# A flamingo block on one core: the expert list made in two parts, and 16 expert blocks woven into the end of attention

## Chip, core and metric

The kernel runs on one core of a Trainium2 chip. The metric is the device time of one execution in microseconds. Times inside an execution are counted from the start of the profiled span.

## What is computed

`x` and `ctx_1024` are 128 sequences of 64 rows of 128 columns (8192 tokens). Cut to what matters:

```python
x = x + tanh(g_xattn) * attention(layernorm(x), ctx, ctx)      # 16 heads of 8, rotary turn on q and k
def ffn(x):                                                    # 8 experts, each token uses 2
    logits = xt @ gate_w.T + gate_b
    top_v, top_i = top_k(logits, 2)
    h0 = xt @ w0[e].T + b0[e];  h1 = xt @ w1[e].T + b1[e]      # 128 -> 256
    out_e = (h0 * silu(h1)) @ w2[e].T + b2[e]                  # 256 -> 128
    return sum(softmax(top_v) * out_e for the two experts)
x = x + tanh(g_ffn) * ffn(layernorm(x))
```

## The kernel before

**Attention stage.** The tokens are 64 tiles of 128 rows. `steps` runs one software pipeline on all engines: in step s, tile s+3 has its first norm, tile s-6 its scores, s-9 its output projection, s-12 its gate, and tile s-18 is scattered. Steps are unrolled at both ends; the middle is a loop of laps of 8 steps. Every four tiles a group is ranked: DVE finds both experts of each row and, with products of PE, the row's place in its expert's region (`PLACE`, L1024 to L1070); POOL works out the two routing weights (L859 to L866) and sends each tile's rows into `rows_by_expert` with two indirect DMAs (L812). `routed` is a ring of 8: ACT writes tile t there (L729) only when the scatter of tile t-8 has landed. The last eight steps (74 to 81) have little else than gate, ranking and scatters of the last tiles.

**The list.** When all tiles are ranked DVE makes the list of 136 blocks (L1075 to L1117): each expert's rows are cut into blocks of 128, and a word for each block holds the first row, the expert, and whether the expert differs from that of the block eight before. SP then fills the last block of each region with pads (L442, 8 DMAs), waits until every scatter and pad has landed (L445 to L449), and starts the blocks.

**Block stage.** `block_steps` runs 136 blocks and 3 steps of drain. In step k: PE turns the rows of block k (L644), makes the result of block k-3 (L653) and the hidden products of k-1 (L667); ACT copies the turned rows (L752), computes silu (L760) and the weighted result `yw` (L766); DVE copies index and weight (L1127, L1128), which needs the result scatter of block k-8 landed, multiplies (L1137) and adds the bias (L1146); POOL scatters each result (L885). SP loads, for every block in order, its rows (L457, when the index and weight of the block eight before are copied) and its expert's weights (L460, when the result of the block eight before has its bias; only if the word says so). At a lap's start it reads 8 words into registers. `rows` and `wall` are rings of 8.

**Final stage.** When all results have landed, SP reads them back in 16 chunks, DVE adds the two of each token, POOL adds them to x, SP stores.

In the listing below, each engine's program is one function; the order of its instructions is the order of its queue.

## Time and profile before

| | us |
|---|---|
| median of 3 runs (lowest, highest) | 670.05 (669.30, 670.76) |
| profiled execution, its own time | 670.23 |
| its span, from first to last instruction | 668.4 |
| PE busy | 546.5 (82%) |
| DVE busy | 492.6 (74%) |
| POOL busy | 449.9 (67%) |
| ACT busy | 441.7 (66%) |
| moved by DMA | 86.11 MB |

PE is TensorE, DVE VectorE, ACT ScalarE, POOL GpSimd, SP SyncE; SPq and the like are an engine's queue, where it issues DMAs. Busy shares are averages over stages with different limits: attention from the start to about 370 us, the end of routing to about 411, blocks to about 624, the final stage to 668.4.

### The profile page before, as it was taken

The numbers are of one execution on the slowest core, as the hardware profiler recorded it, in microseconds if no ns is written. First come the engines' busy times: TensorE is split into PE (matmuls) and PEld (weight loads), VectorE is DVE, ScalarE is ACT, GpSimd is POOL, SyncE is SP. The second block draws the span as 40 slices with busy tenths as digits, with TensorE's granted clock in tenths as the row PEclk, the third lists the DMA queues.
The fourth block names the chain that finished last, engine by engine and source line by source line (L and its number), as shares of the span: only waits on it lengthen the run. The fifth ranks groups of instructions, "written<-read, shape, count | busy, mean of one in ns | idle before, by whom it ended". The sixth has DMA issues, their size and how long they took to land.

```text
span 668.4 us, 23340 instructions
## 1 busy us (share of the span) xinstructions
PE 546.5 (82%) x6379; PEld 448.3 (67%) x6379; DVE 492.6 (74%) x1863; ACT 441.7 (66%) x1215; POOL 449.9 (67%) x643
## 2 busy tenths in 40 slices
PE   1789999999999999999999301999999999999300
PEld 0456777677677777777766201988999999999300
DVE  6478999999999999999998360555666566656332
ACT  1477888888888888888888200666777677776200
POOL 5542457887888888788887764456666666657465
PEclk9899999999999999999999555899999999999755
DMA  3221212323213232121111023897348837589399
GB/s 100 66 66 51 70 51 64 90 64 84 71 61 86 64 86 66 57 75 55 47 41 41 32 64 99 273 318 255 91 116 292 292 93 223 175 289 306 134 326 316
DMA packets 81050, 86.11 MB, mean 129 GB/s; under 512 B 15932, under 2 KB 65503, under 8 KB 81008
## 3 DMA queue, kind: packets, MB, share of 16 engines
q1 hardware_dynamic: 72304, 68.59, 33.9%
q0 software_dynamic: 8448, 16.93, 7.2%
q8 instruction: 21, 0.34, 0.2%
q14 instruction: 21, 0.17, 0.1%
q10 hardware_dynamic: 256, 0.07, 0.1%
HBM read 92.80 MB, written 25.91 MB: 178 GB/s over the span
## 4 chain that ended last, share of the span: by engine, by line
PE 47%; issue 11%; POOL 10%; DMA 10%; DVE 10%; SPq 7%; ACT 3%; ACTq 1%; DVEq 1%; POOLq 0%
PE ps L667 14%; PE ps L653 7%; PE ps L535 5%; PE ps L595 5%; POOL rows_by_expert L812 4%; PE ps L521 4%; DMA k_bd<-results_by_slot 3%; PE ps L579 3%; DMA rows<-rows_by_expert 3%; DMA rows_by_expert<-routed,place_i 2%; SPq L406 2%; DVE peak L982 2%; PE ps L644 2%; PE ps L568 2%; POOL rstd L832 1%
## 5 line engine op out<-in xcount | busy, mean ns | idle before, releaser
L885 POOL DMA_INDIRECT results_by_slot<-yw,home_i x136 | 133.7, 983 | 84.2 <-DVE home_i L1127 66.9
L812 POOL DMA_INDIRECT rows_by_expert<-routed,place_i x128 | 126.9, 992 | 36.9 <-issue 33.2
L667 PE MATMUL ps<-rows_t,wall 128*128 128x128 f32 x1088 | 145.5, 277 | 0.0
L667 PEld LDWEIGHTS ps<-rows_t,wall 128*128 128x128 f32 x1088 | 134.3, 194 | 0.0
L1137 DVE SCALAR_TENSOR_TENSOR act_t<-ps,wall,silu 128x128 f32<-128x128 f32 x272 | 82.9, 346 | 69.6 <-ACT silu L760 65.2
L760 ACT ACTIVATE silu<-ps,wall 128x128 f32<-128x128 f32 x272 | 85.2, 364 | 55.0 <-PE ps L667 54.9
L535 PEld LDWEIGHTS ps<-ident,probs 128*128 128x128 f32 x512 | 54.6, 141 | 56.3 <-issue 37.5
L698 ACT COPY probs_t<-ps 128x512 f32<-128x512 f32 x128 | 68.9, 589 | 30.6 <-PE ps L535 30.5
L653 PE MATMUL ps<-wall,act_t 128*128 128x128 f32 x544 | 84.1, 277 | 1.4 <-DVE act_t L1137 1.4
L982 DVE TENSOR_REDUCE peak<-ps 128x16 f32<-128x1024 f32 x64 | 77.6, 1213 | 5.4 <-PE ps L521 5.2
L989 DVE TENSOR_TENSOR probs<-ps,peak 128x1024 f32<-128x1024 f32 x64 | 78.4, 1224 | 0.2
L521 PE MATMUL ps<-k_bd,q_rot 64*64 64x512 f32 x512 | 70.6, 621 | 9.2 <-DMA k_bd<-k_rot 4.5
L595 PE MATMUL ps<-turned,kq_by_dim 128*128 128x256 f32 x256 | 73.1, 409 | 2.1 <-ACT turned L702 1.4
L736 ACT ACTIVATE probs<-probs 128x512 f32<-128x512 f32 x128 | 72.9, 617 | 0.7 <-DVE probs L989 0.4
L653 PEld LDWEIGHTS ps<-wall,act_t 128*128 128x128 f32 x544 | 71.9, 192 | 2.1 <-DVE act_t L1137 1.8
L535 PE MATMUL ps<-ident,probs 128*128 128x128 f32 x512 | 70.3, 280 | 3.6 <-ACT probs L736 3.4
L644 PE MATMUL ps<-ident,rows 128*128 128x128 f32 x136 | 38.6, 284 | 30.5 <-DMA rows<-rows_by_expert 30.3
L752 ACT COPY rows_t<-ps 128x128 f32<-128x128 f32 x136 | 35.8, 263 | 31.9 <-PE ps L644 31.8
L766 ACT ACTIVATE yw<-y_sb,weight 128x128 f32<-128x128 f32 x136 | 54.3, 399 | 2.0 <-DVE y_sb L1146 2.0
L702 ACT COPY turned<-ps 128x512 f32<-128x512 f32 x75 | 45.1, 601 | 13.4 <-PE ps L549 9.7
L595 PEld LDWEIGHTS ps<-turned,kq_by_dim 128*128 128x128 f32 x256 | 44.0, 191 | 12.2 <-issue 1.4
L961 DVE TENSOR_TENSOR rope_mul<-ps,by_dim 128x512 f32<-128x512 f32 x64 | 44.1, 689 | 10.4 <-PE ps L595 8.3
(135 smaller groups left out, 1056.9 us busy)
## 6 DMA issues: line engine op xcount, KB each, us to landing
wall<-weights_by_expert SPq DMA_DIRECT2D x136, 450.0 KB
rows<-rows_by_expert SPq DMA_DIRECT2D x136, 65.0 KB
k_bd<-results_by_slot SPq DMA_DIRECT2D x16, 512.0 KB, 5.0
x_sb<-in_x SPq DMA_DIRECT2D x64, 64.0 KB, 2.3
ctx_in<-in_ctx SPq DMA_DIRECT2D x64, 64.0 KB
k_bd<-k_rot SPq DMA_DIRECT2D x256, 16.0 KB
out<-x_sb SPq DMA_DIRECT2D x16, 256.0 KB, 4.4
results_by_slot<-yw,home_i POOLq DMA_INDIRECT x136
```

Of the source, the lines that this page charges most:

```text
L521: last = nc.tensor.matmul(score_ps[64 * b:64 * b + 64, u, :], q_rot[rows_u, n, 2 * h + b, :], k_bd[rows_u, n, :, P * h + 64 * b:P * h + 64 ...
L535: last = nc.tensor.transpose(pt_ps[:, u, j * P:(j + 1) * P], probs[:, r, u, 2 * j:2 * j + 2, :].rearrange("p h k -> p (h k)"), ident[:])
L595: last = nc.tensor.matmul(proj_ps[:, 256 * turn:256 * turn + 256], w[:, turn, :], turned[:, r:r + 2, src, :], start=True, stop=True)
L653: last = nc.tensor.matmul(ps[:, 6 + r, 0:D], act_t[:, r, c, :], wall[:, q, 2 * H + c * D:2 * H + (c + 1) * D], start=(c == 0), stop=(c == 1))
L667: last = nc.tensor.matmul(ps[:, 2 * r + w, c * P:(c + 1) * P], wall[:, q, w * H + c * P:w * H + (c + 1) * P], rows_t[:, r, :], start=True, ...
L736: nc.scalar.activation(v, v, ACT.Exp, scale=SCALE).then_inc(exp_done, 1)
L760: nc.scalar.activation(silu[:, r, c, :], ps[:, 2 * r + 1, c * P:(c + 1) * P], ACT.Silu, bias=wall[:, (k - HIDDEN) % 8, WALL - 2 + c:WALL - ...
L812: nc.gpsimd.indirect_dma_start(out=rows_dram, out_offset=bass.IndirectOffsetOnAxis(ap=place_i[:, r, slot:slot + 1], axis=0), in_=routed[:, ...
L885: nc.gpsimd.indirect_dma_start(out=result_dram, out_offset=bass.IndirectOffsetOnAxis(ap=home_i[:, r, :], axis=0), in_=yw[:, r, :], in_offs ...
L982: nc.vector.tensor_reduce(peak[:, r], v, AX.X, ALU.max).then_inc(peak_done, 1)
L989: nc.vector.tensor_tensor(probs[:, r], v, peak[:, r].unsqueeze(3).to_broadcast([P, 2, 8, S]), ALU.subtract).then_inc(shifted, 1)
L1137: last = nc.vector.scalar_tensor_tensor(act_t[:, r, c, :], ps[:, 2 * r, c * P:(c + 1) * P], wall[:, (k - GLU) % 8, WALL - 4 + c:WALL - 3 + c],
```

## The change

The list is made in two parts. The first is made in step 61, in the middle of the last attention steps, from the first 48 tiles: it takes only blocks that are full by then, 88 of them. The second, made when all tiles are ranked, takes what is left of every expert, 48 blocks; the number of blocks stays 136. A part's words now lie in one column, one block to a partition, and go to SP through `block_words` in DRAM. The first eight blocks of each part load their weights whatever they are, and the comparison with the block eight before looks only within its part.

SP sends and fetches the first words after the last keys are placed, loads the weights and rows of blocks 0 to 7, and then stays in the loads of blocks. The 8 pad DMAs stand ahead of laps 3 and 4, the second words are sent ahead of lap 5 and fetched behind it, and the wait for all scatters and pads stands ahead of lap 11.

Block steps 0 to 15 are issued two at a time behind each of the last eight attention steps, on PE, ACT, DVE and POOL. They use one PSUM bank for turned rows and one for results, so each waits for the block before. DVE makes the second list behind step 15, ahead of the loop over the other laps.

```diff
+EARLY_TILES = 48
+EARLY = 88
...
+WOVEN = 2
...
     for k in range(FIRST, LAP + SCATTER):
         step(T // LAP - 1, k)
+        if k >= LAP + SCATTER - 8:
+            for n in range(2 * (k - LAP - SCATTER + 8), 2 * (k - LAP - SCATTER + 9)):
+                block_step(n // 8, n % 8)
 def block_steps(engine, lap):
-    lap(0, 8)
-    with engine.Fori(1, BLOCKS // 8) as ii:
+    with engine.Fori(WOVEN, BLOCKS // 8) as ii:
         lap(ii, 8)
     lap(BLOCKS // 8, BLOCK_DRAIN)
...
+def rows_bank(ii, k):
+    return 4 if woven(ii) else 4 + k % 2
+def result_bank(ii, r):
+    return 5 if woven(ii) else 6 + r
...
-            sp.wait_ge(pad_ready, 1)
-            for quad in (0, 4):
-                for at in listed(mybir.EngineType.SP, pad_i, quad, 4, (E - 1) * REGION + TOKENS):
-                    sp.dma_start(rows_dram[bass.ds(at, P), :], pad_rows[:]).then_inc(pads, 16)
...
+                sp.wait_ge(list_ready, part + 1)
+                sp.dma_start(words_dram[first:first + count, :], blk_word[0:count, part:part + 1]).then_inc(words_in, 16)
+            def fetch_words(part, first, count):
+                sp.wait_ge(words_in, 32 * part + 16)
+                sp.dma_start(blk_words[:, first:first + count],
+                             words_dram[first:first + count, :].rearrange("b a -> a b")).then_inc(words_in, 16)
...
-            load_blocks(0, False)
-            with sp.Fori(1, BLOCKS // 8) as lap:
+            send_words(0, 0, EARLY)
+            fetch_words(0, 0, EARLY)
+            sp.wait_ge(words_in, 32)
+            sp.wait_ge(w_in2, 48 * E + 16)
+            first = listed(mybir.EngineType.SP, blk_words, 0, 8, 16 * E * REGION + 15,
+                           "the list is made from counts of rows on the chip, 128 to a block, clamped to the last expert")
+            for k in range(8):
+                sp.dma_start(wall[:, k, :], wall_dram[bass.ds(first[k] // 2 % 8 * P, P), :]).then_inc(wall_in[k], 16)
+            for q in range(8):
+                sp.wait_ge(scat[q], 32 * ((EARLY_TILES - 1 - q) // 8 + 1))
+            for k in range(8):
+                sp.dma_start(rows[:, k, :], rows_dram[bass.ds(first[k] // 16, P), :]).then_inc(r_in[k], 16)
+            def load_pads(quad):
+                for at in listed(mybir.EngineType.SP, pad_i, quad, 4, (E - 1) * REGION + TOKENS,
+                                 "each is a region's start plus the number of rows in it, at most one per token"):
+                    sp.dma_start(rows_dram[bass.ds(at, P), :], pad_rows[:]).then_inc(pads, 16)
+            for lap in range(1, WOVEN + 1):
+                load_blocks(lap, True)
+            sp.wait_ge(pad_ready, 1)
+            load_pads(0)
+            load_blocks(WOVEN + 1, True)
+            load_pads(4)
+            load_blocks(WOVEN + 2, True)
+            send_words(1, EARLY, BLOCKS - EARLY)
+            load_blocks(WOVEN + 3, True)
+            fetch_words(1, EARLY, BLOCKS - EARLY)
+            with sp.Fori(WOVEN + 4, EARLY // 8) as lap:
+                load_blocks(lap, True)
+            sp.wait_ge(words_in, 64)
+            for q in scat:
+                sp.wait_ge(q, 32 * T // 8)
+            sp.wait_ge(pads, 16 * (E + 1))
+            with sp.Fori(EARLY // 8, BLOCKS // 8) as lap:
                 load_blocks(lap, True)
...
-                    if block_runs(ii, k, ROWS_T + 2):
-                        pe.wait_ge(rt_ready, j - 1)
-                    nc.tensor.transpose(ps[:, 4 + k % 2, 0:P], rows[:, k, 0:D], ident[:]).then_inc(rt_done, 1)
+                    if block_runs(ii, k, ROWS_T + 1):
+                        pe.wait_ge(rt_ready, j)
+                    else:
+                        pe.wait_ge(mixed_ready, T)
+                        pe.wait_ge(v_ready, T)
+                    nc.tensor.transpose(ps[:, rows_bank(ii, k), 0:P], rows[:, k, 0:D], ident[:]).then_inc(rt_done, 1)
                 if block_runs(ii, k, RESULT):
                     j = block(ii, k, RESULT)
                     r = (k - RESULT) % 2
                     q = (k - RESULT) % 8
                     pe.wait_ge(act_done, j + 1)
-                    if block_runs(ii, k, RESULT + 2):
+                    if block_runs(ii, k, RESULT + 1) and woven(ii):
+                        pe.wait_ge(yb_done, j)
+                    elif block_runs(ii, k, RESULT + 2):
                         pe.wait_ge(yb_done, j - 1)
...
                     if block_runs(ii, k, HIDDEN + 2):
                         pe.wait_ge(act_done, j - 1)
+                    elif block_runs(ii, k, HIDDEN) and j == 0:
+                        pe.wait_ge(pt_ready, 2 * T)
+                        pe.wait_ge(shifted, T)
...
+            def count_blocks(n, edges, counts):
+                nc.vector.tensor_tensor(fill[:], base[:], bases[:], ALU.subtract).then_inc(lst, 1)
+                dve.wait_ge(lst, n + 1)
+                nc.vector.tensor_tensor(over[:], fill[:].unsqueeze(2).to_broadcast([P, E, T]),
+                                        edges[:].unsqueeze(1).to_broadcast([P, E, T]), ALU.is_gt).then_inc(lst, 1)
+                dve.wait_ge(lst, n + 2)
+                nc.vector.tensor_reduce(counts[:], over[:], AX.X, ALU.add).then_inc(lst, 1)
+                dve.wait_ge(lst, n + 3)
+                return n + 3
+            def list_words(n, counts, weights, first, part):
+                src, dst = counts, ends
+                for hop in (1, 2, 4):
+                    nc.vector.tensor_copy(dst[:, 0:hop], src[:, 0:hop]).then_inc(lst, 1)
+                    nc.vector.tensor_tensor(dst[:, hop:E], src[:, hop:E], src[:, 0:E - hop], ALU.add).then_inc(lst, 1)
+                    n += 2
+                    dve.wait_ge(lst, n)
+                    src, dst = dst, ends_b if dst is ends else ends
+                for back in range(2):
+                    nc.vector.tensor_scalar(passed[:, back, :], src[:], blk_at[:, back:back + 1], None,
+                                            ALU.is_le).then_inc(lst, 1)
+                if part == 0:
+                    nc.vector.tensor_tensor(start_e[:], src[:], counts[:], ALU.subtract).then_inc(lst, 1)
+                    n += 1
+                n += 2
+                dve.wait_ge(lst, n)
+                nc.vector.tensor_reduce(blk_e[:], passed[:], AX.X, ALU.add).then_inc(lst, 1)
+                nc.vector.tensor_tensor(passed_n[:], passed[:, 0, :], weights[:], ALU.mult).then_inc(lst, 1)
+                dve.wait_ge(lst, n + 2)
+                nc.vector.tensor_reduce(blk_before[:], passed_n[:], AX.X, ALU.add).then_inc(lst, 1)
+                nc.vector.tensor_scalar(blk_live[:], blk_e[:, 0:1], float(E), float(P), ALU.is_lt, ALU.mult).then_inc(lst, 1)
+                nc.vector.tensor_scalar(blk_em[:], blk_e[:], float(E - 1), None, ALU.min).then_inc(lst, 1)
+                dve.wait_ge(lst, n + 5)
+                if first is None:
+                    nc.vector.tensor_tensor(blk_rel[:], blk_at[:, 0:1], blk_before[:], ALU.subtract).then_inc(lst, 1)
+                else:
+                    nc.vector.scalar_tensor_tensor(blk_rel[:], blk_at[:, 0:1], first, blk_before[:],
+                                                   ALU.add, ALU.subtract).then_inc(lst, 1)
+                nc.vector.tensor_tensor(blk_new[:], blk_em[:, 0:1], blk_em[:, 1:2], ALU.not_equal).then_inc(lst, 1)
+                dve.wait_ge(lst, n + 7)
+                nc.vector.tensor_tensor(blk_row[:], blk_rel[:], blk_live[:], ALU.mult).then_inc(lst, 1)
+                nc.vector.tensor_tensor(blk_new[:], blk_new[:], lap_first[:], ALU.max).then_inc(lst, 1)
+                dve.wait_ge(lst, n + 9)
+                nc.vector.scalar_tensor_tensor(blk_row[:], blk_e[:, 0:1], float(REGION), blk_row[:],
+                                               ALU.mult, ALU.add).then_inc(lst, 1)
+                nc.vector.scalar_tensor_tensor(blk_code[:], blk_em[:, 0:1], 2.0, blk_new[:],
+                                               ALU.mult, ALU.add).then_inc(lst, 1)
+                dve.wait_ge(lst, n + 11)
+                nc.vector.scalar_tensor_tensor(blk_word[:, part:part + 1], blk_row[:], 16.0, blk_code[:],
+                                               ALU.mult, ALU.add).then_inc(list_ready, 1)
+                return n + 11
...
+                    if isinstance(ii, int) and 4 * g + 4 == EARLY_TILES:
+                        dve.wait_ge(base_s, g + 1)
+                        list_words(count_blocks(0, marks_full, full), full, full, None, 0)
...
+            steps(dve, step, block_step)
+            dve.wait_ge(base_s, T // 4)
+            nc.vector.tensor_copy(pad_i[:], base[:]).then_inc(pad_ready, 1)
+            n = count_blocks(lst_early, marks, blocks_of)
+            nc.vector.tensor_scalar(taken[:], start_e[:], -1.0, float(EARLY), ALU.mult, ALU.add).then_inc(lst, 1)
+            dve.wait_ge(lst, n + 1)
+            nc.vector.scalar_tensor_tensor(taken[:], taken[:], 0.0, full[:], ALU.max, ALU.min).then_inc(lst, 1)
+            dve.wait_ge(lst, n + 2)
+            nc.vector.tensor_tensor(left[:], blocks_of[:], taken[:], ALU.subtract).then_inc(lst, 1)
+            dve.wait_ge(lst, n + 3)
+            nc.vector.tensor_tensor(weight_e[:, 0:E - 1], left[:, 0:E - 1], taken[:, 1:E], ALU.subtract).then_inc(lst, 1)
+            nc.vector.tensor_copy(weight_e[:, E - 1:E], left[:, E - 1:E]).then_inc(lst, 1)
+            dve.wait_ge(lst, n + 5)
+            nc.vector.tensor_tensor(weight_e[:], weight_e[:], taken[:], ALU.add).then_inc(lst, 1)
+            list_words(n + 6, left, weight_e, taken[:, 0:1], 1)
```

## Rows read from the trace of the kernel before

**Rows 1.** Windows: busy us and count by engine, granted clock, DMA share, GB/s

```profile
370.00:380.00 10.00, 3.60 (x22) 2.50 (x20) 3.71 (x26) 2.77 (x6) 7.63 (x13) 0.55 0.10 33
...
400.00:410.00 10.00, 0.00 (x0) 0.00 (x0) 0.00 (x0) 0.00 (x0) 7.55 (x8) 0.50 0.14 47
...
500.00:600.00 100.00, 99.08 (x883) 98.50 (x883) 64.33 (x338) 72.65 (x272) 65.14 (x67) 1.00 0.70 226
```

**Rows 2.** Timeline, POOL, last tiles (start, duration, what, idle before and releaser)

```profile
385.33 1.04 POOL L812 DMA_INDIRECT rows_by_expert<-routed,place_i  x1 [0.82 <-POOL routed L866]
...
396.04 0.96 POOL L812 DMA_INDIRECT rows_by_expert<-routed,place_i  x1 [0.30 <-issue]
...
399.79 1.04 POOL L812 DMA_INDIRECT rows_by_expert<-routed,place_i  x1 [0.82 <-POOL routed L866]
...
408.72 0.96 POOL L812 DMA_INDIRECT rows_by_expert<-routed,place_i  x1 [0.30 <-issue]
```

**Rows 3.** Timeline, the first expert blocks

```profile
416.49 1.91 PE L667 MATMUL ps<-rows_t,wall 128*128 128x128 f32 x8
...
421.98 1.12 PE L667 MATMUL ps<-rows_t,wall 128*128 128x128 f32 x8
...
424.48 0.99 POOL L885 DMA_INDIRECT results_by_slot<-yw,home_i  x1 [14.80 <-DVE home_i L1127]
```

**Rows 4.** Timeline, PE, two blocks of the steady stage, and its last

```profile
591.05 0.27 PE L644 MATMUL ps<-ident,rows 128*128 128x128 f32 x1
...
592.50 0.27 PE L644 MATMUL ps<-ident,rows 128*128 128x128 f32 x1
...
623.62 0.71 PE L653 MATMUL ps<-wall,act_t 128*128 128x128 f32 x4 [0.52 <-DVE act_t L1137]
```

**Rows 5.** Timeline, SP queue: pads, and weight issues (0.33 us when they load)

```profile
391.52 5.44 SPq L442 DMA_DIRECT2D rows_by_expert<-pad_rows  x8
...
423.12 0.34 SPq L460 DMA_DIRECT2D wall<-weights_by_expert  x1
...
463.23 0.08 SPq L460 DMA_DIRECT2D wall<-weights_by_expert  x1
...
474.31 0.08 SPq L460 DMA_DIRECT2D wall<-weights_by_expert  x1
...
497.51 0.33 SPq L460 DMA_DIRECT2D wall<-weights_by_expert  x1
...
510.48 0.08 SPq L460 DMA_DIRECT2D wall<-weights_by_expert  x1
...
615.89 0.08 SPq L460 DMA_DIRECT2D wall<-weights_by_expert  x1
```

**Rows 6.** Waits of SP's queue over the whole span

```profile
SPq L460 <- DVE y_sb L1146: 6.9, 28, 0.4
```

**Rows 7.** Timeline, DVE and POOL behind the ranking of tiles 44 to 47

```profile
327.47 0.69 DVE L961 TENSOR_TENSOR rope_mul<-ps,by_dim 128x512 f32<-128x512 f32 x1
...
329.20 0.73 POOL L851 TENSOR_TENSOR q_part<-rope_mul,qb_tab 128x256 f32<-128x256 f32 x1
```

**Rows 8.** Timeline, DVE, parts of the old list

```profile
389.63 0.15 DVE L1077 TENSOR_TENSOR fill<-base,bases 128x8 f32<-128x8 f32 x1
...
391.48 0.15 DVE L1091 COPY ends_b<-ends 128x1 f32<-128x1 f32 x1
...
392.35 1.29 DVE L1097 TENSOR_TENSOR passed<-blk_iota,ends_b 128x1088 f32<-128x1088 f32 x1
```

**Rows 9.** Timeline, ACT, where it waited for the landing of a row scatter

```profile
383.99 0.60 ACT L729 ACTIVATE routed<-x_sb,shift,rstd 128x256 f32<-128x256 f32 x1 [2.48 <-DMA rows_by_expert<-routed,place_i]
```

**Rows 10.** Windows of the block stage, as in the first group

```profile
480.00:490.00 10.00, 10.00 (x92) 10.00 (x91) 6.44 (x36) 7.44 (x28) 6.73 (x8) 1.00 0.31 88
...
490.00:540.00 50.00, 49.08 (x437) 48.61 (x436) 31.98 (x169) 35.70 (x134) 32.69 (x34) 1.00 0.72 234
...
500.00:510.00 10.00, 10.00 (x92) 10.00 (x92) 6.44 (x36) 7.36 (x29) 6.73 (x8) 1.00 0.99 336
```

More of the change, by code:

```diff
@@ L39 @@
 NOWHERE = 2 * TOKENS
+EARLY_TILES = 48
+EARLY = 88
+assert EARLY_TILES % 4 == 0 and EARLY % 8 == 0
+assert EARLY * P + E * (P - 1) < 2 * EARLY_TILES * P + P
 NORM1, XN, TURN, VALUE, SCORE, PROB, BACK, WO, XN2, GATE, TOP, SCATTER = -3, 0, 1, 3, 6, 7, 8, 9, 11, 12, 13, 18
@@ L73, in groups, with steps @@
     return (k - lag) % 4 == 0 and runs(ii, k, lag)
-def steps(engine, step):
+def steps(engine, step, block_step):
     for k in range(NORM1, FILL):
@@ L97, in block, with woven @@
     return 8 * ii + (k - lag)
+def woven(ii):
+    return isinstance(ii, int) and ii < WOVEN
+def rows_bank(ii, k):
+    return 4 if woven(ii) else 4 + k % 2
+def result_bank(ii, r):
+    return 5 if woven(ii) else 6 + r
 def block_runs(ii, k, lag):
@@ L634, in step @@
                     last.then_inc(misc_done, 1)
-            steps(pe, step)
             def block_step(ii, k):
@@ L674, in lap @@
                     block_step(ii, k)
+            steps(pe, step, block_step)
             block_steps(pe, lap)
@@ L741, in step @@
                     nc.scalar.activation(odds[:], gap[:], ACT.Exp).then_inc(odds_s, 1)
-            steps(act, step)
             def block_step(ii, k):
@@ L751, in block_step @@
                         act.wait_ge(h0_done, j - 1)
[L752 removed]
+                    nc.scalar.copy(rows_t[:, k % 2, :], ps[:, rows_bank(ii, k), 0:P]).then_inc(rt_ready, 1)
                 if block_runs(ii, k, HIDDEN):
@@ L771, in lap @@
                     block_step(ii, k)
+            steps(act, step, block_step)
             block_steps(act, lap)
@@ L873, in step @@
                     norms(ii, k)
-            steps(pool, step)
             def block_step(ii, k):
@@ L892, in lap @@
                     block_step(ii, k)
+            steps(pool, step, block_step)
             block_steps(pool, lap)
@@ L1070, in step @@
                     nc.vector.tensor_copy(place_i[:, tiles, :], place_f[:]).then_inc(place_i_s, 1)
-            steps(dve, step)
-            dve.wait_ge(base_s, T // 4)
-            nc.vector.tensor_copy(pad_i[:], base[:]).then_inc(pad_ready, 1)
-            nc.vector.tensor_tensor(fill[:], base[:], bases[:], ALU.subtract).then_inc(lst, 1)
-            dve.wait_ge(lst, 1)
-            nc.vector.tensor_tensor(over[:], fill[:].unsqueeze(2).to_broadcast([P, E, T]),
-                                    marks[:].unsqueeze(1).to_broadcast([P, E, T]), ALU.is_gt).then_inc(lst, 1)
@@ L1082, in _ @@
-            dve.wait_ge(lst, 2)
-            nc.vector.tensor_reduce(blocks_of[:], over[:], AX.X, ALU.add).then_inc(lst, 1)
-            dve.wait_ge(lst, 3)
-            nc.vector.tensor_copy(ends[:], blocks_of[:]).then_inc(lst, 1)
-            dve.wait_ge(lst, 4)
-            n = 4
-            src, dst = ends, ends_b
-            for hop in (1, 2, 4):
-                nc.vector.tensor_copy(dst[:, 0:hop], src[:, 0:hop]).then_inc(lst, 1)
-                nc.vector.tensor_tensor(dst[:, hop:E], src[:, hop:E], src[:, 0:E - hop], ALU.add).then_inc(lst, 1)
-                n += 2
-                dve.wait_ge(lst, n)
-                src, dst = dst, src
```

81 lines of the change are left out of this document (35 added, 46 removed).

## Prediction, made before the changed kernel ran

> **What bounds the kernel now.** I read the page's own slices first and then the windows by stage. Between 20 and 355 us every engine is nearly full; from 410 to 624 us the expert blocks run; between them lies a trough. In [rows 1] the reader is to see it: at 370 to 380 us PE is 36% busy at about half clock (granted 0.55), at 400 to 410 us PE, DVE and ACT do nothing, and POOL alone is 76% busy. The chain of waits says the same: followed back from the first blocks it runs on POOL from scatter to scatter through the whole trough and into the attention stage, with two detours over a row scatter that ACT needs landed before it reuses a slot eight tiles later. POOL issues one indirect scatter every 1.27 us [rows 2] (0.96 busy, 0.30 idle before it), 16 of them for the last eight tiles; the last starts at 408.72 us and the chain gives it 2.29 us to land. Only then does SP load the first block, and POOL sends the first block's result at 424.48 us [rows 3]. This trough is what the change aims at.
>
> The second reading is the block stage. PE is 99% busy [rows 1], one block every 1.45 us [rows 4], so PE looks like the bound. But SP issues two transfers per block in program order. Between the same point of two successive laps of 8 blocks it takes 11.08 us when no weights are loaded and 12.97 us when all eight are [rows 5], so a weight load costs SP 0.236 us more, and PE's eight blocks take 11.60 us. SP is thus slower than PE in laps that load weights and 0.5 us faster in laps that don't. Check on the whole: 16 laps with 56 loads give 16 x 11.08 + 56 x 0.236 = 190.5 us; SP took 192.8 (from the weight issue of block 7 at 423.12 to that of block 135 at 615.89, [rows 5]), and in all that time waited only 6.9 us at its weight issue [rows 6]. Whoever adds work to SP in this stage moves the end.
>
> **How many weight loads.** A block loads its 450 KB of weights only if the block eight earlier had another expert. The reference's inputs fix the routing; counted with the reference, the experts end with 11, 10, 35, 12, 28, 20, 11 and 4 blocks (131 of 136), and min(8, blocks) per expert, the clamped blocks at the end counted with the last, gives 64 loads. The short and long issues on SP's queue show just these runs. After 48 tiles the full blocks are 8, 7, 25, 8, 21, 14, 8, 2. The first list takes 88 of them (8, 7, 25, 8, 21, 14, 5, 0) and needs 8+7+8+8+8+8+5 = 52 loads; the second list goes through all experts again (3, 3, 10, 4, 7, 6, 6 and the rest), and 45 of its 48 blocks load. So 97 loads in place of 64: two lists cost 33 loads that one list does not.
>
> **Term 1, the first list on DVE.** It stands in the attention step that ranks tiles 44 to 47. DVE goes on to the next step's rotary product at 327.47 with no idle time before it [rows 7]. Cost: fill, compare and reduce over 128x512 as in the old list, 389.63 to 391.48 less 0.21 for a copy that goes = 1.64 us [rows 8]; three hops 391.48 to 392.35 = 0.87; then seven dependent stages on 8 columns or fewer, each taken at the 0.27 of a hop, 1.9: 4.4 us together. POOL's q_part needs that product (ready 328.16, POOL starts 329.20), so 1.0 us is slack and POOL is late by 3.4 us; from there POOL's chain has almost no gap. I take +3.5; bounds 0 (DVE loses its norm work after this step and catches up) and +4.4.
>
> **Term 2, weights early.** SP is free after 351.5 us, so list words, 8 weight loads and 8 row loads go out at about 352 to 367 us; 8 x 0.59 MB is some 13 us of the DMA engines. They meet the scatters whose landing ACT waits for [rows 9]. Data is there long before block 0 needs it. Bounds: nothing, since few landings fall into that time, and +2.5, one more wait like ACT's 2.48 [rows 9]; I take +1.
>
> **Term 3, the woven stage.** The first woven step that matters starts with POOL's scatter at 385.33 us. POOL does the two tiles as before, to 391.7. Block 0 cannot start before ACT's 383.99 + 0.60 [rows 9], because ACT's block steps stand behind it. From there at half clock: copy 0.3, hidden 1.9, the last tile's transpose and gate 1.7, hidden 1.9, transposes 1.0, result 1.0, silu and weighting 1.4 and gaps: about 9.8 us, result 0 at 394.5 (durations of the first blocks, [rows 3], where the same hidden product takes 1.91 at half clock and 1.12 once it is full). POOL waits 2.8 us for it. Up to result 7 it then issues 8 results and 8 row scatters, 16 x 1.28 = 20.5, and the routing weights (397.0 to 399.79, 2.5 more than a normal gap [rows 2]): 417.5. DVE's step for block 15 waits until result 7 has landed: 419.5. Then 1.0 for that step, then the **second list**, which is in nobody's shadow: 0.1 + 1.64 + five stages 1.2 + 0.87 + 1.9 = 5.7 us. POOL covers it with results 8 to 12, PE does not. Three more block steps at between 1.45 and 2.9 us (half clock), taken at 6.0, give the y of block 15 at 432.2 us; with terms 1 and 2, 436.7.
>
> **Term 4, SP from there.** SP's lap for blocks 16 to 23 waits for exactly that y. After it come 14 laps with 29 + 45 loads: 14 x 11.08 + 74 x 0.236 = 172.6 us; the pads, 5.44 [rows 5] and two register loads of 0.5, formerly free under the scatters, 6.4; words out and in 1.0. Sum 180.0. The 48 blocks of the second list must also pass the DMA engines. A block without weights costs 0.31 x 10 / 6.9 = 0.45 us of all 16 engines; in 490 to 540 us, 0.72 x 50 = 36 us for 34.5 blocks and 16 loads, so 1.28 per load [rows 10]. 45 x 1.28 + 48 x 0.45 = 79.2 against SP's 6 x 11.08 + 45 x 0.236 = 77.1. Both are above PE's 69.6; the DMA adds 2.1. Last weight issue: 436.7 + 182.1 = 618.8. Before, PE ended 8.4 us after it (615.89 [rows 5] to 624.3 [rows 4]). So PE ends at 627.2 instead of 624.3, the last 44.1 us are untouched, the span is 671.3, the profiled time 1.83 more, 673.1. The profiled run (670.23) stood 0.2 above the median of three; I say 673.0.
>
> Beside this: in the window 500 to 510 us the engines moved 336 GB/s at share 0.99 [rows 10]. The Trainium skill (DMA: Bandwidth & Descriptors, Specifications) gives about 358 GB/s as the limit of HBM for one core. The second list moves 45 x 461 + 48 x 132 KB = 27.1 MB; by the row's rate that is 80.6 us, by the page's 75.6, which would lie below SP's 77.1 and take the DMA's 2.1 us out of the sum, leaving SP.
>
> So the change starts blocks some 25 us earlier (near 389 in place of 414 us), but they run at POOL's pace (two per four scatters, 5.1 us, not 2.9), and what is left of the lead is eaten by list stalls, pads on SP, 33 loads and a second list bound by transfers.
>
> **Rivals.** (a) *PE sets the pace after all* (faster). The 99% speak for it; the laps of 12.97 against 11.60 speak against it, but SP has up to 8 blocks of ring lead and the loads may hide in it. Then 120 block steps x 1.45 = 174.0 follow 436.7: PE ends at 610.7, time 656.6. It decides where a lap that loads takes SP under 11.6 us. (b) *The woven stage is PE's, not POOL's* (slower). PE would be 57% busy, and with gaps its clock is at half below 370 us [rows 1]; two blocks then cost 5.8 plus the single-bank handshakes, some 7 us against POOL's 5.1, over four pairs +7.6: 680.7. Against it: some 7 us of nearly steady work brought the full clock back at 421 us [rows 3]. (c) *The attention stage absorbs terms 1 and 2* (no change to slightly faster): 4.5 less, 668.5. For it: DVE's norm work ends there; against: POOL's gapless chain.
>
> **How the numbers follow.** Forecast 0.45 (its own range 669.5 to 677.5), (a) 0.18, (b) 0.17, (c) 0.20. A change of 0.2% (1.3 us) is about what a measurement of this kernel can tell from none. Faster: (a) and half of (c), 0.26; same: a third of (c) and the forecast's lower edge, 0.16; slower 0.58. The range takes (b)'s price with some spread, and between (c) and (a) goes as far as 0.08 are left out: 660 to 682.
>
> **What would show it.** Right: SP's weight issues number 97 long ones; after about block 40 PE waits for rows or weights and its busy share in the block stage falls from 99% to near 93%; laps of the second list take 13 us or more, DMA share near 1; the scatter of result 0 near 398 us and of result 12 near 433 us; DVE's second list 5 to 6 us with PE idle in it; POOL's q_part after the first list 3 to 4 us late. Wrong: if second-list laps take 11.6 us, (a) holds; if the woven pairs take 7 us with POOL idle, (b); if the last row scatter's place shows no delay at 330 us, (c).

## The result, and the profile after

The changed kernel is slower: 675.93 us, median of four runs (675.01 to 676.66), against 669.79 us for the kernel before (four runs, 669.3 to 670.76). The ratio is 1.0089 with the interval [1.0069, 1.0109]. The forecast was 673.0. The profiled execution took 675.01 us around a span of 673.3 us; that span is 4.9 us longer than the one before, and the forecast had 671.3.

The windows by stage come first, as for the kernel before (us of the window, then busy us and count of PE, PEld, DVE, ACT and POOL, then granted clock, DMA share, GB/s):

```profile
358.00:360.00 2.00, 1.94 (x46) 1.30 (x41) 1.62 (x6) 1.07 (x3) 1.22 (x3) 1.00 0.00 0
362.00:364.00 2.00, 0.00 (x0) 0.00 (x0) 1.87 (x7) 0.00 (x0) 1.52 (x2) 0.83 0.20 67
370.00:380.00 10.00, 8.21 (x131) 5.93 (x123) 6.70 (x33) 7.44 (x16) 5.69 (x11) 0.99 1.00 362
400.00:410.00 10.00, 8.68 (x62) 8.29 (x62) 5.18 (x32) 7.10 (x19) 5.71 (x7) 0.79 0.47 144
...
500.00:510.00 10.00, 10.00 (x92) 10.00 (x91) 6.27 (x35) 7.48 (x28) 6.69 (x7) 1.00 0.33 93
540.00:620.00 80.00, 76.87 (x634) 72.42 (x633) 47.35 (x242) 53.21 (x196) 47.08 (x49) 1.00 0.99 344
```

The trough of [rows 1] is gone: at 400 to 410 us PE works 8.68 of 10 us, where it did nothing. The end of the block stage is new: from 540 to 620 us the transfers run at share 0.99 and 344 GB/s, and PE is 96% busy. And there is a hole that nobody had forecast: at 362 to 364 us PE and ACT do nothing. From 358 to 360 us the DMA engines moved nothing, but that alone says little: in the kernel before they moved nothing from 362 to 364 us either, and PE was 90% busy.

The timeline of POOL and ACT around that hole (start, duration, what, and the idle time before it with what ended it):

```profile
327.84 0.45 POOL L945 TENSOR_TENSOR x_sb<-x_sb,alike 128x128 f32<-128x128 f32 x1
331.60 0.72 POOL L925 TENSOR_TENSOR q_part<-rope_mul,qb_tab 128x256 f32<-128x256 f32 x1 [3.31 <-DVE rope_mul L1092]
...
341.79 0.73 POOL L925 TENSOR_TENSOR q_part<-rope_mul,qb_tab 128x256 f32<-128x256 f32 x1 [0.81 <-DVE rope_mul L1092]
...
346.68 0.20 POOL L902 TENSOR_TENSOR neg_mean<-mv,minus_one 128x4 f32<-128x4 f32 x1 [1.28 <-DVE mv L1190]
...
363.44 0.96 POOL L886 DMA_INDIRECT rows_by_expert<-routed,place_i  x1 [0.30 <-issue]
372.08 0.19 POOL L902 TENSOR_TENSOR neg_mean<-mv,minus_one 128x4 f32<-128x4 f32 x1 [7.68 <-DVE mv L1190]
```

```profile
365.70 0.60 ACT L801 ACTIVATE routed<-x_sb,shift,rstd 128x256 f32<-128x256 f32 x1 [6.58 <-DMA rows_by_expert<-routed,place_i]
```

The first pair answers to [rows 7]: the first list holds POOL's q_part up by 3.31 us. The next two lines are waits for DVE of 0.81 and 1.28 us that the kernel before doesn't have: DVE is still behind. The last line and ACT's are the hole. ACT waits 6.58 us for a row scatter to land (its longest such wait before was the 2.48 of [rows 9]), PE waits for ACT, DVE for PE, and POOL, with 0.9 us idle at this same step before, now waits 7.68. The chain of waits (start, duration, piece) gives the scatter's own time:

```profile
354.80 1.03 POOL rows_by_expert L886
355.83 0.30 issue
356.14 9.48 DMA rows_by_expert<-routed,place_i
...
365.70 0.60 ACT routed L801
```

In the kernel before, the row scatters of 320 to 380 us land in 2.3 to 4.0 us, median 2.5; this one took 9.48. What was issued just then stands on SP's queue:

```profile
355.13 0.58 SPq L467 DMA_DIRECT2D rows_by_expert<-pad_rows  x1
355.75 0.43 SPq L469 DMA_DIRECT2D weights_by_expert<-b_cols  x1
356.23 0.61 SPq L474 DMA_DIRECT2D block_words<-blk_word  x1
364.51 0.23 SPq L479 DMA_DIRECT2D blk_words<-block_words  x1
368.21 5.39 SPq L501 DMA_DIRECT2D wall<-weights_by_expert  x8
...
440.92 0.10 SPq L491 DMA_DIRECT2D wall<-weights_by_expert  x1
441.56 1.94 SPq L510 DMA_DIRECT2D rows_by_expert<-pad_rows  x4
...
569.46 0.33 SPq L491 DMA_DIRECT2D wall<-weights_by_expert  x1
...
582.59 0.33 SPq L491 DMA_DIRECT2D wall<-weights_by_expert  x1
...
619.64 0.08 SPq L491 DMA_DIRECT2D wall<-weights_by_expert  x1
```

The 88 list words go out at 356.23 us, SP can fetch them only at 364.51 (it waits some 7.6 us for the first transfer), and the eight weight loads, which I had suspected, start at 368.21, after the hole. The lower lines answer to [rows 5]: block 23's weight issue, which waits for the y of block 15, the pads behind it, a lap of the second list that takes 13.13 us (all eight blocks load), and the last issue. From block 23's issue on 74 of SP's weight issues are long, as forecast; the bytes moved rose from 86.11 to 101.37 MB, which is 33 loads of 461 KB.

Between hole and laps lies the woven stage. POOL's scatters of tile 56 and of results 0, 6, 7 and 12, to be held against [rows 2] and [rows 3]; then DVE: its wait in the step ahead of the second list, the list's first and last operation, and the y of block 15; then PE behind the list:

```profile
396.64 1.03 POOL L886 DMA_INDIRECT rows_by_expert<-routed,place_i  x1 [0.82 <-POOL routed L940]
...
405.76 0.99 POOL L958 DMA_INDIRECT results_by_slot<-yw,home_i  x1 [2.71 <-issue]
...
423.47 0.99 POOL L958 DMA_INDIRECT results_by_slot<-yw,home_i  x1 [0.30 <-issue]
...
427.30 0.99 POOL L958 DMA_INDIRECT results_by_slot<-yw,home_i  x1 [0.31 <-issue]
...
439.15 1.00 POOL L958 DMA_INDIRECT results_by_slot<-yw,home_i  x1 [0.30 <-issue]
```

```profile
428.26 0.15 DVE L1213 CAST home_i<-rows 128x1 int32<-128x1 f32 x1 [0.94 <-DMA results_by_slot<-yw,home_i]
...
429.15 0.44 DVE L1244 CAST pad_i<-base 128x8 int32<-128x8 f32 x1
...
434.71 0.16 DVE L1075 SCALAR_TENSOR_TENSOR blk_word<-blk_row,blk_code 128x1 int32<-128x1 f32 x1
...
440.12 0.29 DVE L1232 TENSOR_TENSOR y_sb<-ps,wall 128x128 f32<-128x128 f32 x1 [0.28 <-PE ps L721]
```

```profile
436.09 1.22 PE L721 MATMUL ps<-wall,act_t 128*128 128x128 f32 x4 [5.22 <-DVE act_t L1223]
437.10 1.91 PE L738 MATMUL ps<-rows_t,wall 128*128 128x128 f32 x8
...
627.73 0.71 PE L721 MATMUL ps<-wall,act_t 128*128 128x128 f32 x4 [0.27 <-DVE act_t L1223]
```

Tile 56's scatter is 11.3 us later than in [rows 2]; the first list and the hole account for it, as the second table below shows. POOL waits 2.71 us for result 0, and from there, apart from one gap for the routing weights, two results and two row scatters follow each other every 5.1 to 5.4 us. The list takes 5.7 us and PE stands 5.22 us behind it. Last, the waits of SP's queue in the laps (442 to 625 us), as [rows 6]: total, times, longest.

```profile
SPq L491 <- DVE y_sb L1232: 5.4, 21, 0.3
```

SP almost never waits for an engine there; it and its transfers set the pace.

| piece of the span, us | forecast | measured | difference |
|---|---|---|---|
| start to SP's weight issue for block 23 | 436.7 | 440.9 | +4.2 |
| from there to the last weight issue | 182.1 | 178.7 | -3.4 |
| to PE's last matmul | 8.4 | 8.8 | +0.4 |
| to the end of the span | 44.1 | 44.9 | +0.8 |
| span | 671.3 | 673.3 | +2.0 |

So the total is near partly by luck: errors of both signs nearly cancel. The first needs a cause. POOL's neg_mean steps, one every four tiles, say where the lateness arises. Ahead of the first list the changed kernel stands 0.9 us earlier, though it does the same work up to there. The kernel before with one transfer added at 350 us (below) stands 0.8 us earlier at this step too, so this is spread between executions, and the last column takes it out:

| POOL's neg_mean | before | after | late, 0.9 added |
|---|---|---|---|
| ahead of the first list | 321.66 | 320.77 | 0 |
| behind it | 332.82 | 335.33 | 3.4 |
| next | 342.02 | 346.68 | 5.6 |
| next | 352.52 | 357.12 | 5.5 |
| behind the hole | 360.72 | 372.08 | 12.3 |
| next two | 370.54, 377.84 | 381.87, 389.17 | 12.2 |

The list costs 5.5 us, the hole 6.7, and nothing else adds to it.

### The profile page after: what moved, and what is told of

It is laid out like the page before. It is cut to its first block, busy times and chain, and to the rows that moved or that the text cites. A ratio compares the mean times of both kernels' runs of the same rounds, so it can differ in the third digit from the quotient of the medians.

```text
span 673.3 us, 23174 instructions
## 1 busy us (share of the span) xinstructions
PE 560.7 (83%) x6379; PEld 457.4 (68%) x6379; DVE 494.6 (73%) x1895; ACT 445.5 (66%) x1217; POOL 448.2 (67%) x644
## 2 busy tenths in 40 slices
DMA packets 85974, 101.37 MB, mean 151 GB/s; under 512 B 16627, under 2 KB 66198, under 8 KB 85927
## 4 chain that ended last, share of the span: by engine, by line
PE 44%; DVE 15%; DMA 12%; issue 11%; SPq 8%; POOL 5%; ACT 3%; DVEq 1%; ACTq 1%; POOLq 0%
PE ps L738 10%; PE ps L721 6%; PE ps L659 5%; PE ps L599 5%; DMA rows<-rows_by_expert 5%; PE ps L585 5%; DVE peak L1113 3%; DMA k_bd<-results_by_slot 3%; PE ps L643 3%; DMA rows_by_expert<-routed,place_i 2%; SPq L438 2%; SPq L491 2%; PE ps L710 2%; PE ps L632 2%; POOL rows_by_expert L886 2%
## 5 line engine op out<-in xcount | busy, mean ns | idle before, releaser
L738 PE MATMUL ps<-rows_t,wall 128*128 128x128 f32 x1088 | 147.9, 280 | 0.0
L738 PEld LDWEIGHTS ps<-rows_t,wall 128*128 128x128 f32 x1088 | 136.6, 197 | 0.1
L721 PE MATMUL ps<-wall,act_t 128*128 128x128 f32 x544 | 87.8, 285 | 9.7 <-DVE act_t L1223 5.5
L721 PEld LDWEIGHTS ps<-wall,act_t 128*128 128x128 f32 x544 | 72.6, 194 | 12.4 <-issue 5.7
L659 PEld LDWEIGHTS ps<-turned,kq_by_dim 128*128 128x128 f32 x256 | 44.3, 193 | 15.9 <-DVE rope_mul L1092 4.2
L774 ACT COPY turned<-ps 128x512 f32<-128x512 f32 x75 | 45.2, 603 | 11.6 <-PE ps L613 8.4
L1092 DVE TENSOR_TENSOR rope_mul<-ps,by_dim 128x512 f32<-128x512 f32 x64 | 44.1, 689 | 11.5 <-PE ps L659 9.3
L801 ACT ACTIVATE routed<-x_sb,shift,rstd 128x256 f32 (+1 forms) x64 | 37.9, 592 | 16.2 <-DMA rows_by_expert<-routed,place_i 15.0
L780 ACT COPY v_bd<-ps 64x128 f32<-64x128 f32 x128 | 34.3, 268 | 20.3 <-PE ps L643 17.9
```

The lines of the kernel that those rows point to most:

```text
L659: last = nc.tensor.matmul(proj_ps[:, 256 * turn:256 * turn + 256], w[:, turn, :], turned[:, r:r + 2, src, :], start=True, stop=True)
L721: last = nc.tensor.matmul(ps[:, result_bank(ii, r), 0:D], act_t[:, r, c, :], wall[:, q, 2 * H + c * D:2 * H + (c + 1) * D], start=(c == 0) ...
L738: last = nc.tensor.matmul(ps[:, 2 * r + w, c * P:(c + 1) * P], wall[:, q, w * H + c * P:w * H + (c + 1) * P], rows_t[:, r, :], start=True, ...
```

## The experiments

The medians of the kernel before in the three groups of runs were 669.34 us (19 runs, first four experiments), 670.2 (8, next four) and 669.35 (15, last three). Two theories on the hole. A: the 88 words of 4 bytes, written by one transfer side by side into DRAM, take long to be confirmed, and the scatter under way is confirmed only behind them ("confirmed" is when the semaphore of a transfer has counted it as landed). B: it is something else that the change set there (bias columns, pads' row, weights).

**Words apart.** The same 88 words, but each 512 bytes from the next in DRAM.

```diff
-words_dram = nc.dram_tensor("block_words", [BLOCKS, 1], I32, kind="Internal").ap()
+words_dram = nc.dram_tensor("block_words", [BLOCKS, 128], I32, kind="Internal").ap()
-sp.dma_start(words_dram[first:first + count, :], blk_word[...])
+sp.dma_start(words_dram[first:first + count, 0:1], blk_word[...])
```

> Each list word gets a line of its own in DRAM (512 bytes from word to word); the bytes and the number of packets stay. In the changed kernel the first words took until 8 us after their issue to land, a row scatter issued beside them took 9.5 us, and POOL idled 7.7 us. Theory A (words that share a DRAM line are confirmed one after the other, and the semaphore of the scatter waits behind them): words land in 2 to 3 us, POOL's gap goes, time 675.9 less 6 to 8 = 668 to 670. Theory B (small writes are slow wherever they go, or the bias columns ahead of them are): no change, 675 to 677.

668.9 us (10 runs), ratio 0.9987 [0.9968, 1.0006]: about 7 us better than the change as it was. SP's queue in this kernel, and then the last line of the row scatters' summary for 340 to 400 us, first of the changed kernel, then of this one:

```profile
357.59 0.57 SPq L474 DMA_DIRECT2D block_words<-blk_word  x1
360.85 0.90 SPq L480 DMA_DIRECT2D blk_words<-block_words  x1
```

```profile
DMA to landing us min/median/max: 2.3/2.7/9.5
```

```profile
DMA to landing us min/median/max: 2.3/2.4/5.6
```

The same number of words of the same size is confirmed in under 3.3 us instead of 8, and the longest landing falls from 9.5 to 5.6 us (4.0 in the kernel before). So the cost comes from the words being neighbours, not from their being small or many.

**Words in SBUF.** The column of words is written straight into the row that SP reads, without DRAM.

```diff
-sp.dma_start(words_dram[first:first + count, :], blk_word[0:count, part:part + 1])
-sp.dma_start(blk_words[:, first:first + count], words_dram[...].rearrange("b a -> a b"))
+sp.dma_start(blk_words[0:1, first:first + count], blk_word[0:count, part:part + 1])
```

> The words go from their column straight into the one-partition table in SBUF, in one transfer without DRAM. Theory A and theory B's first half (it is the small writes to DRAM): landing of the neighbouring scatter falls to 2.5 to 4 us, the gap of 7.7 us on POOL goes but for 0 to 2, and SP loses a fetch: 667 to 670. Theory B's second half (the 1024 packets of bias columns, 16 bytes each, written just ahead): the gap stays at 5 us or more, 673 to 676.

668.92 us (10 runs), ratio 0.999 [0.9972, 1.0007], span 668.0; the longest landing is 3.3 us. Block 23's weight issue stands at 436.43 us (forecast 436.7) and the last at 615.64, 179.2 later. This is the base of all later kernels.

**Bias columns early.** In the changed kernel the transfer of the bias columns goes ahead of the first expert's weights, at 29.5 us, so that it is over when the words go out.

```diff
+            sp.wait_ge(b_cols_done, 1)
+            sp.dma_start(wall_dram.rearrange("(e p) c -> p e c", p=P)[:, :, 2 * H + 3 * D:WALL],
+                         b01_cols[:].rearrange("p (e c) -> p e c", c=4)).then_inc(w_in2, 16)
```

> The transfer of the bias columns (1024 packets of 16 bytes into DRAM) moves from just ahead of the first words to the start, ahead of the first expert's weights; the words stay as they are. If the words alone cause the wait: POOL's gap stays 6 to 8 us, time 674.5 to 676.5. If the bias columns are the cause or half of it: the gap falls to 4 us or less and the time to 669 to 673.

675.21 us, ratio 1.0077 [1.0052, 1.0102]; the words are sent at 357.90 us, fetched at 364.52, the longest landing is 7.9 us, and POOL still waits 6.7 us. B is out for the bias columns. The words are fetched 6.6 us after they are sent here, 8.3 in the changed kernel.

**Before, with the words.** The kernel before, plus one transfer of 88 neighbouring 4-byte words that nobody reads, issued at 349.95 us.

```diff
+sp.dma_start(words_dram[0:88, :], word_col[0:88, :]).then_inc(words_in, 16)
+sp.wait_ge(words_in, 16)
```

> The kernel before, with one transfer more: 88 values of 4 bytes from a column into neighbouring words of DRAM, behind the bias columns; nothing reads them. If such a write holds up the scatters around it: ACT waits 6 to 7 us for a scatter near 355 us and the time is 674 to 678. If it costs nothing by itself (the wait in the changed kernel then comes from something else that changed): 669 to 671.

```profile
358.65 0.60 ACT L734 ACTIVATE routed<-x_sb,shift,rstd 128x256 f32<-128x256 f32 x1 [4.78 <-DMA rows_by_expert<-routed,place_i]
```

675.57 us, ratio 1.0085 [1.0062, 1.0108]: this one transfer of 352 bytes makes the old kernel 6.2 us slower, as much as the whole change did. POOL then waits 6.71 us at the neg_mean that it passed after 0.92 before, and stays 5.8 us late. A holds from both sides. The 48 words of the second list, which no run tests alone, fit it on a smaller scale: behind their issue at 466.72 us in the changed kernel DVE waits 1.2 us for a result scatter and PE idles 1.1; with the words in SBUF neither engine waits more than 0.3 us there.

**Few reloads.** The words in SBUF, and in the second list a block loads weights only if its expert number is lower than that of the block eight earlier, so only 8 load in place of 45; most blocks of that list compute with another expert's weights.

```diff
-nc.vector.tensor_tensor(blk_new[:], ..., ALU.not_equal)
+nc.vector.tensor_tensor(blk_new[:], ..., ALU.not_equal if part == 0 else ALU.is_lt)
```

> Words in SBUF as in the run before (668.9 us), and in the second list only its first 8 blocks load weights, 8 loads in place of 45: the comparison is made one that never holds, so the later blocks of that list are computed with other experts' weights. Theory of the prediction (SP's queue and the DMA rate set the pace of the second list): its laps fall from 13.1 us to PE's 11.6, six of them, so 8 to 9 us less, 660 to 661. Rival (PE sets the pace, loads hide in the ring's lead): 667 to 669.

663.73 us, ratio 0.9903 [0.9877, 0.9928]. The windows 540 to 600 us, first with the 45 loads (words in SBUF), then with few:

```profile
540.00:600.00 60.00, 56.87 (x471) 53.88 (x470) 34.91 (x182) 39.85 (x147) 36.18 (x37) 1.00 0.98 337
```

```profile
540.00:600.00 60.00, 59.14 (x520) 58.29 (x520) 37.71 (x200) 42.88 (x160) 38.70 (x41) 1.00 0.51 160
```

POOL sends 41 results instead of 37 in the same 60 us. SP's laps fall from 13.3 (564.91 to 578.21) to 11.3 us (565.82 to 577.07), and from block 23's issue to the last it takes 170.0 instead of 179.2 us, 9.2 less for 37 loads, 0.25 us each (the forecast had 0.236). In the median 5 to 6 us arrive: in the profiled run block 23's issue stood 2.3 us later and the last stage took 1.9 more, which nothing in the profile explains.

**Not woven.** Words in SBUF, and all 16 blocks of the two unrolled laps behind the last attention step in place of inside the last eight.

```diff
-        if k >= LAP + SCATTER - 8:
-            for n in range(2 * (k - LAP - SCATTER + 8), 2 * (k - LAP - SCATTER + 9)):
-                block_step(n // 8, n % 8)
+    for n in range(8 * WOVEN):
+        block_step(n // 8, n % 8)
```

> Words in SBUF, but the 16 block steps are issued behind the last attention step and not between the last eight. Theory of the prediction (from its first tail scatter on POOL has the same scatters to issue in either order, and DVE's step for block 15 waits for result 7): result 7 lands some 6 us later because four more pairs of row scatters stand ahead of it, so 4 to 6 us more, 673 to 675. Rival 1 (weaving hides the whole work of 16 blocks): 15 us more or above, 684. Rival 2 (the order is indifferent, as the second list and SP's pads take up the difference): 668 to 670.

676.45 us, ratio 1.0097 [1.0064, 1.0129], some 7 us more than woven. Result 0 is sent at 416.49 instead of 401.66 us, but result 7 at 425.53 instead of 423.22, so that of 15 us of head start POOL, which has the same scatters to issue in either order, leaves 2.3. The second list starts 6.4 us later (431.22 instead of 424.78), and so does block 23's weight issue (442.79). The expected 4 to 6 us were 7.

**First list moved.** Words in SBUF, and the first list stands at the end of a later attention step, behind the rotary product.

```diff
+if isinstance(ii, int) and s == 67:
+    list_words(count_blocks(0, marks_full, full, True), full, full, None, 0)
```

> Words in SBUF. Only the counts are copied in the step that ranks tiles 44 to 47; the rest of the first list is made six steps later, when DVE has no norms of new tiles and no rotary products. Prediction's term 1 (the list delays POOL's chain by 3.3 us): 3 us less, 665 to 666.5. Rival (POOL's lateness is made good further on anyway, or comes back at the new place): 668 to 669.5.

666.89 us, ratio 0.9958 [0.994, 0.9976]; block 23's issue at 433.39 us, 3.0 earlier. The list's price on POOL's chain was real and about half of it comes back. The new place isn't free either: POOL keeps the pace of the kernel before up to 352 us (within 0.3 us) and then waits 4.31 us for DVE where 0.92 were.

**Pads on ACT.** As the last one, and the eight pad transfers with their register loads stand on ACT's queue instead of SP's.

```diff
-            load_pads(0)      # SP, between two laps
-            load_pads(4)      # SP, one lap later
+            act.wait_ge(pad_ready, 1)
+            for quad in (0, 4):
+                for at in listed(mybir.EngineType.Activation, pad_i, quad, 4, (E - 1) * REGION + TOKENS, ...):
+                    nc.scalar.dma_start(rows_dram[bass.ds(at, P), :], pad_rows[:]).then_inc(pads, 16)
```

> As e7, and the 8 pad transfers with their register loads go from SP's queue to ACT's, behind block step 15, where ACT waits for DVE's second list. Prediction's term 4 (every microsecond on SP from there on moves the end, and the pads take 6.4): 4 to 6.5 us less than e7, 659 to 662. Rival (the ring's lead covers the pads): the same as e7; and if ACT is late after the list, up to 2 us more.

663.65 us, ratio 0.9914 [0.9886, 0.9941]: the best version, 6.5 us below the kernel before, and 3.2 below the last one, where 4 to 6.5 were expected. Block 23's issue stays where it was (433.49 us): ACT issues the pads while it would wait for DVE's second list. From there SP needs 174.5 us, 4.3 less than the last one's 178.8. The two laps that carried the pads give 2.2 of that (23.9 instead of 26.1). Another 2.5 come in the last six laps (77.2 instead of 79.7), whose loads are the same; why is not known.

**List at 56 tiles.** As the last one, with the first list made after 56 tiles for 104 blocks (and three steps later), which leaves 87 loads instead of 97.

> As e8, but the first list is made from 56 tiles and holds 104 blocks, the second 32. Counted with the reference the weight loads are 56 + 31 = 87 in place of 97. By SP's queue 10 loads are 2.4 us; against it the first rows now wait for tile 55, 0 to 2 us. Expected 661 to 663.5 against e8's 663.7. Rival (loads are hidden): the same as e8 or up to 2 us more.

663.7 us, ratio 0.9918 [0.9887, 0.9948]. No gain beside 663.65; ten loads at 0.24 us each would be 2.4, which is inside the spread of four runs, so this one stays open.

**Second list late.** As pads on ACT, but DVE makes the second list before lap 7 and not behind the woven blocks, and SP runs its early laps in a loop instead of unrolled.

```diff
+with dve.Fori(WOVEN, LATE_LIST) as ii:
+    lap(ii, 8)
...
+with dve.Fori(LATE_LIST, BLOCKS // 8) as ii:
+    lap(ii, 8)
```

> As e8, but DVE makes the second list behind the lap of blocks 48 to 55, in a stage in which SP's queue is slower than PE, and the words are sent ahead of lap 9. In e8 the list stands ahead of block step 16 and PE idles some 5 us in it. Theory (SP is the bound, so a pause of DVE of 5.5 us in a lap of loads is hidden by the ring, while at the old place it stood between POOL's last woven scatters and SP's restart): 4 to 5.5 us less than e8, 658 to 660. Rival (the pause costs the same wherever it stands): 663 to 664.5.

671.66 us, ratio 1.0045 [1.0027, 1.0063]: 8 us worse, against what I expected. The windows 485 to 495 and 495 to 505 us of this kernel, then of the one that it is compared with:

```profile
485.00:495.00 10.00, 7.41 (x63) 6.94 (x61) 7.56 (x43) 4.92 (x18) 5.38 (x6) 1.00 0.66 226
495.00:505.00 10.00, 7.98 (x57) 7.99 (x58) 5.58 (x31) 4.69 (x18) 3.44 (x4) 0.83 0.14 40
```

```profile
485.00:495.00 10.00, 10.00 (x90) 9.90 (x89) 6.07 (x34) 7.16 (x27) 6.30 (x7) 1.00 0.55 177
495.00:505.00 10.00, 10.00 (x92) 10.00 (x92) 6.50 (x35) 7.34 (x29) 6.70 (x8) 1.00 0.38 96
```

Here the list (490.01 to 495.44 us) is a full stall: POOL sends 10 results instead of 15 in these 20 us, the granted clock falls to 0.83, and SP's lap around it takes 16.4 us instead of 11.5.

At the old place, taking the list away brings nothing: result 12 is sent at 431.66 us without it and at 431.92 with it, and block 23's issue is at 434.80 and 433.49. It would be wrong to read from this that the list was free there. ACT's eight pad issues stand at the same place in both kernels. ACT and the engine that waits for it, first with the list at the old place (DVE 422.14 to 427.64), then with it gone from there:

```profile
423.02 4.74 ACTq L838 DMA_DIRECT2D rows_by_expert<-pad_rows  x8
...
428.34 0.33 PE L699 MATMUL ps<-ident,rows 128*128 128x128 f32 x1 [4.58 <-ACT rows_t L812]
```

```profile
424.53 4.68 ACTq L837 DMA_DIRECT2D rows_by_expert<-pad_rows  x8
...
430.30 0.61 DVE L1219 SCALAR_TENSOR_TENSOR act_t<-ps,wall,silu 128x128 f32<-128x128 f32 x2 [3.90 <-ACT silu L819]
```

With the list gone DVE waits 3.90 us for ACT, and PE 4.52 as before: the pads hold the chain as long as the list did. No run takes both away, so what the list costs at its old place stays open.

From block 23's issue to the last, SP took 183.7 instead of 174.5 us. Of the 9.2 the lap around the list has 5.0, the three looped laps at the front 1.0 (12.8, 11.4 and 13.0 us against 12.3, 11.6 and 12.4 unrolled), and the last six 2.5 (79.7 against 77.2, the same difference as between "First list moved" and "Pads on ACT"). What caused that last part these runs don't show.

**Both.** The last two together (56 tiles and the late list).

> e9 and e10 together: first list of 104 blocks from 56 tiles, second list behind the lap of blocks 48 to 55. If both hold and add: 656.5 to 658.5. If the reload term is nothing, as e10. It is the fastest version that these experiments point to.

670.0 us, ratio 1.0008 [0.9995, 1.0021]. It lies 6.3 us above the version that differs only in the late list and SP's looped laps, which confirms the miss; beside the late list the 56 tiles give 1.7.

## Why the prediction held in part, and where it failed

**Bound of the block stage: right.** SP and its transfers pace it. Few reloads is the test: without 37 of the loads the laps fall from 13.3 to 11.3 us, which rules out rival (a), where PE would have paced (11.60 a lap with or without loads). SP's 182.1 us from block 23 on were 178.7. The pads were priced too high: the two laps that carry them took 25.7 us (440.92 to 466.58), forecast 2 x 11.08 + 6.4 = 28.6, and this is 2.9 of the 3.4 us. PE's busy share, which was to fall to near 93%, fell to 96% only (540 to 620 us); its count tells more, 7.9 matmuls per us instead of the 8.8 of [rows 1]. Whether a full lap of 13.1 to 13.3 us is SP's own (12.97) or the transfers' (13.2 by the forecast's sum, share 0.99) stays open: both come from the loads.

The rate tells something on that: 344 GB/s at share 0.99 over 80 us. The Trainium skill (DMA: Bandwidth & Descriptors, Specifications) gives about 358 GB/s as HBM's limit for one core; the measured rate stays 4% under it over these 80 us. Over 10 us from 370 us on the same trace shows 362 GB/s, slightly above the page's figure, so it isn't a bound for a short stretch.

**Term 1, the first list: right at its first step, too small as a whole.** +3.5 was forecast, from DVE's 4.4 us less the slack of 1.0; POOL's q_part was late by 3.31. DVE's 4.4 came exactly (326.43 to 330.83 us). But DVE does not catch up: at the next two steps POOL waits 0.81 and 1.28 us more, and the list has cost 5.5 us, above the forecast's bound of 4.4. The slack of one step was taken off as if the next ones had it too, which explains 1.0. The other 1.1 is more than the list's own length: DVE idled 1.28 us at 340.1 where 0.16 were before, and why stays open. Rival (c), that the stage absorbs it, is out.

**Term 2: the step that failed.** It gave the early transfers +1 us, at most +2.5, and named 13 us of weight traffic as their cost; the hole took 6.7. The weights run at 368 us and later, through the busiest stretch of the trace (362 GB/s at 370 to 380 us), and POOL's lateness doesn't grow there. The cost was in a transfer of 352 bytes, which the term didn't price: it stands in term 4 with the words out and in at 1.0 us, as SP's issue time, as if nobody waited for them to be confirmed. The experiments give the price three times: about 7 us by setting the words apart, about 7 by keeping them in SBUF, 6.2 by adding them to the kernel before.

**Term 3, the woven stage: right but for one wait.** POOL's wait for result 0 (2.8 forecast, 2.71), the 5.1 us per pair and the list's 5.7 us came as forecast, and rival (b) with its 7 us per pair is out. From tile 56's scatter to block 23's issue it took 44.3 us, forecast 46.9. The 2.6 us arise ahead of the second list. The forecast let DVE's step ahead of it wait until result 7 has landed, at 419.5 in its count. But that step copies the index of block 14, which needs result 6: sent at 423.47 us and landed by 428.2, which is 416.9 in that count. So the list began at 417.8 (429.15 less the 11.3 of lateness) and not at 420.5. Behind it three block steps took 6.05 us (434.87 to 440.92), forecast 6.0.

"In nobody's shadow" also fits the changed kernel: the chain of waits runs through the list's operations and on over DVE and PE at half clock. What the list costs there no run measures. It is less than its length: the y of block 15 also needs, in the same DVE step, result 9 landed, which POOL sent at 432.74 us. With the quickest landing of 2.3 us and 1.1 us of DVE's step, an estimate from these rows, that y could have come at 436.1 at the earliest instead of 440.4, so at most some 4 us of the 5.7 could be won.

**The sum.** Terms 1 and 2 were forecast at +4.5 at tile 56's scatter and came at +11.3 (12.2 less the 0.9 of lead ahead of them), so +6.8; the woven stage gave -2.6, SP -3.4, and the end of PE and span +1.2: 2.0 us above the forecast span. The sign and the bound of the block stage held. Little was missing for a gain: with the words in SBUF the change is even with before (668.92), with the first list moved too 666.89, with the pads off SP 663.65.

## What to carry to other kernels

Price a transfer by who waits behind it for its confirmation, not by its bytes: a few hundred bytes as neighbouring 4-byte writes into DRAM cost this kernel 6.7 us, while 13 us of weight traffic beside the same kind of scatters cost nothing that shows. When a run takes work away and nothing is won, look at what else stood at that place before calling the work free: here eight pad issues on ACT held the chain in the list's stead. The same list moved into the steady stage cost 5.0 of its 5.4 us. And a loop whose issuing queue has no slack takes every added load at full price (0.25 us each here), so move work to a queue that waits anyway.

## What the runs showed of the hardware

- One transfer of 88 neighbouring 4-byte words into DRAM took 8.3 us from its issue to be confirmed (6.6 in another run); at 512 bytes' distance it was under 3.3 us. An indirect scatter of another queue, which began 0.1 us before the words were issued, was confirmed after 9.48 us instead of 2.7. This agrees with a rule of the Trainium skill (DMA: Bandwidth & Descriptors, Queues, rings and completion order): the increment of a semaphore lands only after every earlier write of its DMA engine, across that engine's queues. These runs can't tell it from a transfer that holds the engines themselves up. The same page (Specifications) says that below 512 bytes the engine does a read-modify-write; here words of 4 bytes were slow side by side and quick apart, so the size alone doesn't give the cost.
- A column of 88 words goes from 88 partitions into one partition's row of SBUF in one transfer, and no row scatter from 340 to 400 us landed later than 3.3 us.
- PE's idle time cost it its clock each time. In the hole PE idled from 360.6 us, and the granted clock was 0.83 at 362 to 364 us and 0.50, the lower of its two levels, at 364 to 370 us. Behind the second list it was 0.50 at 436 to 440 us, where the hidden products of a block take 1.91 us instead of 1.06. Behind the late list it was 0.50 at 498 to 500 us.
